# Keys cast out of PSUM by ScalarE, split by TensorE subtractions and moved to the score rows by DMA within SBUF

**Profiler page.** The page is one execution under the profiler, slowest core; times in us unless marked ns, Lnnn a source line. Parts: engine busy times, 40 slices in busy tenths (PEclk is TensorE's granted clock), DMA queues, the critical chain, the costliest instruction groups (busy, mean ns, idle before and its releaser), DMA issues.

```text
span 240.0 us, 4469 instructions
## 1 busy us (share of the span) xinstructions
PE 169.4 (71%) x1625; PEld 137.7 (57%) x1625; DVE 162.2 (68%) x423; ACT 118.8 (49%) x189; POOL 118.7 (49%) x171
## 2 busy tenths in 40 slices
PE   0000014447979989597797779797999799989994
PEld 0000002226858869375554556595879677978894
DVE  5999999993495555779782768784946633575411
ACT  0410548854575267757975956038363565431120
POOL 5089277759505135514667464067333754361242
PEclk9999999999999999979999999999999999999999
DMA  7792220000000400000000000000000000000001
GB/s 198 215 381 65 74 102 0 0 0 0 3 3 4 176 0 1 0 3 0 7 0 4 3 0 5 4 1 1 3 26 25 0 3 22 25 1 22 22 3 44
DMA packets 5668, 8.68 MB, mean 36 GB/s; under 512 B 1616, under 2 KB 5008, under 8 KB 5264
## 3 DMA queue, kind: packets, MB, share of 16 engines
q1 hardware_dynamic: 4496, 7.36, 9.3%
q10 hardware_dynamic: 1088, 1.05, 1.4%
q0 software_dynamic: 64, 0.00, 0.0%
HBM read 7.26 MB, written 1.05 MB: 35 GB/s over the span
## 4 chain that ended last, share of the span: by engine, by line
PE 47%; DVE 31%; issue 7%; ACT 7%; POOL 5%; DMA 2%; POOLq 0%; DVEq 0%; ACTq 0%
PE PS L1295 7%; PE PS L1288 7%; PE PS L1227 4%; PE PS L1070 3%; PE PS L1213 3%; PE PS L1125 3%; PE PS L1194 3%; PE PS L1191 3%; DVE negm L876 2%; PE PS L1261 2%; PE PS L1135 2%; PE PS L1115 2%; DVE xn L676 2%; POOL rstd L379 2%; PE PS L1154 2%
## 5 line engine op out<-in xcount | busy, mean ns | idle before, releaser
L488 POOL TENSOR_TENSOR g_l<-cx,g_h 128x256 fp32r<-128x256 f32 x32 | 23.7, 749 | 32.8 <-DVE g_h L968 32.8
L876 DVE TENSOR_REDUCE negm<-PS 128x2 f32<-128x512 f32 (+1 forms) x48 | 31.9, 685 | 9.6 <-PE PS L1194 8.9
L632 ACT ACTIVATE parts<-PS 128x384 f32<-128x384 f32 x64 | 28.1, 491 | 18.4 <-PE PS L1214 17.6
L353 POOL TENSOR_SCALAR_AFFINE_SELECT parts<-parts 128x256 f32<-128x256 f32 x64 | 25.0, 407 | 23.3 <-ACT parts L632 23.2
L645 ACT ACTIVATE cx<-PS 128x256 f32<-128x256 f32 x32 | 12.3, 384 | 38.1 <-PE PS L1288 30.5
L1295 PE MATMUL PS<-W_h,g_h 128*128 128x256 f32 x64 | 19.8, 310 | 2.7 <-ACT cx L645 2.4
L379 POOL TENSOR_TENSOR rstd<-vare,half_neg 128x2 f32<-128x2 f32 x12 | 10.7, 895 | 20.7 <-DVE vare L666 20.7
L968 DVE CAST g_h<-cx 128x256 fp32r<-128x256 f32 x32 | 10.9, 349 | 14.8 <-ACT cx L645 14.5
L1191 PE MATMUL PS<-caus_b,ident_b 128*128 128x256 bf16 (+1 forms) x48 | 15.2, 317 | 6.6 <-DVE negm L876 5.8
L1288 PE MATMUL PS<-wT_l,W_h 128*128 128x256 f32 x64 | 18.1, 282 | 0.0
L1288 PE MATMUL PS<-wT_h,W_h 128*128 128x256 f32 x64 | 18.0, 282 | 0.0
(11 more groups left out here) (198 smaller groups left out, 530.9 us busy)
## 6 DMA issues: line engine op xcount, KB each, us to landing
swT_s<-in_swT SPq DMA_DIRECT2D x1, 2048.0 KB, 9.0
x<-in_W1T SPq DMA_DIRECT2D x1, 1024.0 KB, 5.1
x<-in_W2T SPq DMA_DIRECT2D x1, 1024.0 KB, 4.8
out<-x SPq DMA_DIRECT2D x8, 128.0 KB, 1.8
x<-in_x ACTq DMA_DIRECT2D x2, 256.0 KB, 4.6
x<-in_x SPq DMA_DIRECT2D x2, 256.0 KB, 4.2
cx<-in_ctx SPq DMA_DIRECT2D x2, 256.0 KB, 6.4
cx<-in_ctx ACTq DMA_DIRECT2D x2, 256.0 KB, 6.6
```

The source lines that it names most:

```text
L353: return nc.gpsimd.affine_select(out=ap, in_=ap, pattern=pattern, base=base, channel_multiplier=mul, compare_op=op, fill=fill)
L488: nc.gpsimd.tensor_tensor(g_l[:, m, :], gT[:, n % 2, :], g_h[:, m, :].bitcast(F32), ALU.subtract).then_inc(g_low, 1)
L632: nc.scalar.activation(prob[:, u % NPROB, :], PS[:, 3 + u % 2, 0:S + P], ACT.Exp, scale=ATT_SCALE).then_inc(exp_done, 1)
L876: nc.vector.tensor_reduce(to, PS[:, n % 2, :].rearrange("p (h k) -> p h k", k=keys), AX.X, ALU.max, negate=True).then_inc(max_done, 1)
```

**Starting point.**

| what | value |
|---|---|
| time, median of 3 | 244.61 us (242.54 to 245.31) |
| time of the profiled execution | 242.08 us |
| its span | 240.0 us |
| PE busy | 169.4 us, 71% of the span |
| DVE busy | 162.2 us, 68% |
| ACT busy | 118.8 us, 49% |
| POOL busy | 118.7 us, 49% |
| chain that ended last, by engine | PE 47%, DVE 31%, issue 7%, ACT 7%, POOL 5%, DMA 2% |
| mean granted TensorE clock | 0.993 |

**Task.**

```python
x = x + tanh(g_xattn[0]) * (fp8(layernorm(x)) @ fp8(ctx) + mask)        # fp8: quantised and back, one scale per tensor
x = x + tanh(g_ffn[0])   * router_of_experts(layernorm(x))             # top 2 of 8 experts, gelu, w3
x = x + tanh(g_xattn[1]) * causal_attention(q=layernorm(x), k=ctx, v=ctx)   # 16 heads of 16
x = x + tanh(g_ffn[1])   * block_ffn(layernorm(x))                     # top 4 of 16 blocks, gelu
# x, ctx: (4, 256, 256) f32; mask: (4, 1, 256) f32
```

**Change tried.** The context is transposed in f32 by TensorE, once, after ScalarE has put the features in an order in which a head's feature index comes first (`kperm`). ScalarE casts the transposed keys from PSUM to bf16 (high part); TensorE multiplies that by a negated identity and so subtracts it in the same PSUM banks; the remainder is cast (middle part), subtracted, and what is left is cast (low part). All of this stands at the head of ScalarE's and TensorE's orders. Six DMAs bring the parts to the six groups of rows of `kst`, and one brings ones to its last three rows. The mask stays one row and is added in the fp8 product's banks by a matmul of one row, scaled by the product of the two scales. The key casts, remainders, transposes and copies of before are gone, as are the mask's operations on GpSimd. The load of W1, which overwrites x, waits for all first residuals and stands behind the key DMAs in SyncE's order.

```diff
         ident_b = sbuf("ident_b", [P, P], BF16)
+        ident_n = sbuf("ident_n", [P, P], BF16)
         caus_b = sbuf("caus_b", [P, P], BF16)
...
         wr_h, wr_l = (sbuf(n, [P, C, E1], F32R) for n in ("wr_h", "wr_l"))
+        with ExitStack() as before_blocks:
+            quant_m = before_blocks.enter_context(nc.sbuf_tensor("quant_m", [P, 2 * B, C * S], F32))
+            kperm = before_blocks.enter_context(nc.sbuf_tensor("kperm", [P, T, D], F32))[:]
+            mask_row = before_blocks.enter_context(nc.sbuf_tensor("mask_row", [1, B, D], F32))[:]
+            mask_scale = before_blocks.enter_context(nc.sbuf_tensor("mask_scale", [1, P], F32))[:]
+            table_first = before_blocks.enter_context(nc.sbuf_tensor("table_first", [P, 1], F32))
         W1_h, W1_l = (sbuf(n, [P, C, FF], F32R) for n in ("W1_h", "W1_l"))
...
-        parts = sbuf("parts", [P, T * H * KS], BF16)
...
+        qparts = sbuf("qparts", [P, 2 * TB * H * KQ], BF16)
+        qpart = qparts[:].rearrange("p (a t h k d) -> p a t h k d", a=2, t=TB, h=H, k=6)
+        ones_rows = qparts[0:3 * 32, 0:C * S]
+        prob = sbuf("prob", [P, NPROB, S + P])
+        kpart = prob[:].rearrange("p a s -> p (a s)").bitcast(BF16).rearrange("p (k c s) -> p k c s", k=3, c=C)
         kst = sbuf("kst", [P, H, B * S], BF16)
...
-        def key_bank(i):
-            return (2 if i < KEYS_ROUTER else 0) + i % 2
+        key_ps = PS[:, 2:6, :].rearrange("p (n c) s -> p n c s", c=C)
+        def half_keys(a, n):
+            return a[:, :, TB * S * n:TB * S * (n + 1)]
+        def key_at(h):
+            return C * (h % HC) + h // HC
...
                 sp.wait_ge(in_ctx[b], 16)
-            sp.dma_start(bias_s, mask.rearrange("b o d -> o b d").broadcast_to((P, B, D))).then_inc(in_mask, 16)
+            sp.dma_start(mask_row, mask.rearrange("b o d -> o b d")).then_inc(in_mask, 16)
             sp.dma_start(swT_s[:], swT).then_inc(in_sw, 16)
...
             sp.dma_start(wr_s[:], wrT).then_inc(in_wr, 16)
-            sp.wait_ge(xn_done, B)
-            sp.wait_ge(xb_done, B)
+            sp.wait_ge(rows_one, 1)
+            sp.dma_start(kst[KQ:KS, :, :], ones_rows).then_inc(ones_in, 16)
+            for part, groups in enumerate(((0, 3, 5), (1, 4), (2,))):
+                sp.wait_ge((kh_done, km_done, kl_done)[part], 2)
+                for k in groups:
+                    sp.dma_start(kst[HD * k:HD * (k + 1), :, :], kpart[:, part, :, :]).then_inc(key_in, 16)
+            sp.wait_ge(x1_done, B)
             sp.dma_start(raw_w, W1T.rearrange("p c n -> p (c n)")).then_inc(in_W1, 16)
...
             nc.gpsimd.memset(half_neg[:], -0.5)
+            nc.gpsimd.memset(ones_rows, 1.0).then_inc(rows_one, 1)
             nc.gpsimd.iota(iota_e[:], [[1, E1]], base=0, channel_multiplier=0, allow_small_or_imprecise_dtypes=True)
...
             nc.gpsimd.tensor_scalar(ident_b[:], ident[:], 0.0, 1.0, ALU.add, ALU.mult).then_inc(consts, 1)
+            nc.gpsimd.tensor_scalar(ident_n[:], ident[:], 0.0, -1.0, ALU.add, ALU.mult).then_inc(neg_made, 1)
             pool.dma_start(tg[:, 0:2], row(g_xattn).broadcast_to((P, 2))).then_inc(in_g, 16)
...
-            kv = kpart.rearrange("p t h k d -> p (t h) k d")
-            half = T * H // 2
-            def key_rest(n):
-                v = slice(half * n, half * (n + 1))
-                pool.wait_ge(kh_done, n + 1)
-                nc.gpsimd.tensor_tensor(heads(krest)[:, v], heads(cx[:])[:, v], kv[:, v, 0, :], ALU.subtract).then_inc(krest_done, 1)
             pool.wait_ge(stats[0], 1)
             nc.gpsimd.tensor_tensor(rstd[:, 0, :], vare[:, 0, :], half_neg[:], ALU.pow).then_inc(rstd_done[0], 1)
-            key_rest(0)
-            key_rest(1)
-            pool.wait_ge(in_mask, 16)
-            pool.wait_ge(tanh_done, 1)
-            link(nc.gpsimd.tensor_scalar(bias_s, bias_s, tg[:, 0:1], 0.0, ALU.mult, ALU.add))
-            def add_bias(b):
-                pool.wait_ge(in_x[b], 16)
-                nc.gpsimd.tensor_tensor(tiles(xb, b), tiles(x0, b), bias_s[:, b:b + 1, :].broadcast_to((P, TB, D)),
-                                        ALU.add).then_inc(xb_done, 1)
...
             for b in range(B):
-                add_bias(b)
-            for b in range(B):
                 round_ctx(b)
...
-            nc.gpsimd.memset(krow[:, :, :, KQ:KS].rearrange("p t h r -> p (t h) r"), 1.0).then_inc(kl_done, 1)
...
-            kv = kpart.rearrange("p t h k d -> p (t h) k d")
-            half = T * H // 2
+            act.wait_ge(consts, 1)
+            nc.scalar.copy(table_first[:], ident[:, 0:1])
             for b in range(B):
                 act.wait_ge(in_ctx[b], 16)
-            for n in range(2):
-                v = slice(half * n, half * (n + 1))
-                nc.scalar.copy(kv[:, v, 0, :], heads(cx[:])[:, v]).then_inc(kh_done, 1)
+                nc.scalar.copy(tiles(kperm, b).rearrange("p t (c d h) -> p (t c) h d", c=C, h=HC),
+                               tiles(cx, b).rearrange("p t (c h d) -> p (t c) h d", c=C, h=HC)).then_inc(kperm_done, 1)
+            for part, (ready, made) in enumerate(((kT_ps, kh_done), (krest_ps, km_done), (klow_ps, kl_done))):
+                for n in range(2):
+                    act.wait_ge(ready, n + 1)
+                    nc.scalar.copy(half_keys(kpart[:, part, :, :], n), key_ps[:, n, :, :]).then_inc(made, 1)
             act.wait_ge(in_g, 32)
...
-            def key_copy(i):
-                t, half = divmod(i, 2)
-                act.wait_ge(kT_ps, i + 1)
-                nc.scalar.copy(kst[0:KS, 8 * half:8 * half + 8, P * t:P * (t + 1)],
-                               PSB[0:KS, key_bank(i), :].rearrange("k (h s) -> k h s", h=8)).then_inc(kst_done_a, 1)
             scale(0)
...
             qxT_copy(1)
-            for k in (3, 5):
-                nc.scalar.copy(kv[:, :, k, :], heads(cx[:]))
-            act.wait_ge(krest_done, 2)
-            nc.scalar.copy(kv[:, :, 1, :], heads(krest))
             qxT_copy(2)
-            nc.scalar.copy(kv[:, :, 4, :], heads(krest)).then_inc(km_done, 1)
             ln_apply(x1, 1, 0).then_inc(y_done, 1)
...
             nc.scalar.copy(vaug[:, :, :, 0:HD].rearrange("p t h d -> p (t h) d"), heads(cx[:])).then_inc(vaug_done, 1)
-            key_copy(4)
-            key_copy(5)
             act.wait_ge(route_top, 1)
             nc.scalar.activation(rt_e, rt_d, ACT.Exp).then_inc(route_exp, 1)
-            key_copy(6)
-            key_copy(7)
...
             nc.vector.tensor_scalar(fscale[:], fscale[:], FP8_MAX, None, ALU.mult).then_inc(fscale_done, 1)
+            dve.wait_ge(fscale_done, 1)
             ln_apply(x0, 0, 3).then_inc(xn_done, 1)
+            nc.vector.tensor_scalar(mask_scale, ones[0:1, :], fscale[0:1, 0:1], fscale[0:1, 1:2], ALU.mult, ALU.mult).then_inc(mask_scaled, 1)
             link(nc.vector.tensor_tensor(deq[:], amaxb[:, 0:1], amaxb[:, 1:2], ALU.mult))
...
             def first_residual(b):
-                dve.wait_ge(xb_done, b + 1)
                 dve.wait_ge(xatt_ps, b + 1)
-                nc.vector.scalar_tensor_tensor(flat(tiles(x1, b)), PS[:, 2 + b, :], deq[:, 0:1], flat(tiles(xb, b)),
+                nc.vector.scalar_tensor_tensor(flat(tiles(x1, b)), PS[:, 2 + b, :], deq[:, 0:1], flat(tiles(x0, b)),
                                                ALU.mult, ALU.add).then_inc(x1_done, 1)
...
                 first_residual(b)
-            dve.wait_ge(km_done, 1)
-            kv = kpart.rearrange("p t h k d -> p (t h) k d")
-            nc.vector.tensor_tensor(kv[:, :, 2, :], heads(krest), kv[:, :, 1, :], ALU.subtract).then_inc(kl_done, 1)
-            def key_copy(i):
-                t, half = divmod(i, 2)
-                dve.wait_ge(kT_ps, i + 1)
-                nc.vector.tensor_copy(kst[0:KS, 8 * half:8 * half + 8, P * t:P * (t + 1)],
-                                      PSB[0:KS, key_bank(i), :].rearrange("k (h s) -> k h s", h=8)).then_inc(kst_done_v, 1)
-            for i in range(KEYS_ACT.start):
-                key_copy(i)
...
                 pe.wait_ge(qc_done, b + 1)
+                if b == 0:
+                    pe.wait_ge(kl_done, 2)
+                    pe.wait_ge(mask_scaled, 1)
+                    pe.wait_ge(in_mask, 16)
+                nc.tensor.matmul(PS[:, 2 + b, :].rearrange("p (t d) -> p t d", t=TB), mask_scale, mask_row[:, b:b + 1, :].broadcast_to((1, TB, D)),
+                                 start=True, stop=False, skip_group_check=True)
                 for t in range(TB):
...
                         last = nc.tensor.matmul(PS[:, 2 + b, D * t:D * (t + 1)], qxT[:, b, c, P * t:P * (t + 1)],
-                                                qc[:, TB * b + c, :], start=(c == 0), stop=(c == C - 1))
+                                                qc[:, TB * b + c, :], start=False, stop=(c == C - 1), skip_group_check=True)
                 last.then_inc(xatt_ps, 1)
...
-            def key_copied(n):
-                scalar = len([i for i in KEYS_ACT if i < n])
```

(85 more changed lines are left out.)

**Forecast.** Up to the first scaling the kernel was taken to be bound by VectorE, slowed beside GpSimd. Savings of 6.5 + 4 + 3 = 13.5 us, less 2 us given back, led to 233 us, range 228.5 to 239 us.

**Effect.** New time over old: 0.958, so faster.

The changed kernel takes 234.44 us (234.24 to 238.09, four runs) against 244.0 us (242.54 to 245.31, four runs): a ratio of 0.958, 95% interval 0.950 to 0.966. Measured again beside the experiments it took 233.73 us (233.04 to 234.78) against 244.73 us (240.61 to 246.08, seven runs), a ratio of 0.965 (0.956 to 0.974). Four of those seven runs were slow ones (244.73 to 246.08 us), and the ratio is taken over the other three (240.61 to 243.56 us), so by it the gain is 8.5 us and not the 11.0 us between the medians. The forecast was 233 us, 228.5 to 239.

The account below looks back on a forecast made before the run.

Parts of the forecast that it names:

- VectorE freed of GpSimd ahead of the scales: Up to the scale factors: five small operations about 1 us instead of 4.7, the stretch 3.4 instead of 6.5; about 6.5 us earlier.
- The new key work fits ahead of the scales: Ahead of the scales: four copies and six casts, about 1 us each on idle ScalarE, end at about 17 to 18 us.
- The mask rows on TensorE are under 1 us each and hide behind VectorE: Rounding stage, which stays: four mask rows on TensorE, under 1 us each, hidden behind VectorE.
- The router starts 4 us earlier beyond the scales: Last norm transposes and router: GpSimd's 2.67 us power no longer slowed, key transpose delays of 1.95 and 1.71 us gone; about 4 us.
- The expert stage saves 3 us: Expert stage: three pairs of key transpose groups leave TensorE, the first of them 1.22 us; about 3 us saved.
- The give-back: 2 us returned: idler TensorE may run first expert matmuls slowly; small VectorE router operations fall beside GpSimd's residual additions.
- The rival: Six 512 KB SBUF transfers delay W1 to 80 us, needed about 62: about 251 us; slower by over 1% given 0.05.

**Why the prediction was right in its total, and where its steps missed.**

**The main cause: VectorE freed of GpSimd ahead of the scales. Right.** The forecast put 6.5 of 13.5 us there. With the remainders of the keys and the mask's additions off GpSimd, the scales came at 19.81 instead of 26.72 us, 6.9 us earlier. GpSimd's two jobs alone, subtractions of the size of the key remainders and scaling and additions of the size of the mask's, put back into the changed kernel with results that nobody reads, cost 7.4 us (241.16 against 233.73 us), where the whole change gained 8.5 to 9.6 us. In the traces they bring the scales and the router 6.6 us later and the first score row 5.7 us later. The small operations slowed by the length of GpSimd's, not by a share: the same 128x8 operation took 0.17 us alone and 1.97 us beside a remainder of 2.11 us, and both ended within 0.03 us of each other. The Trainium skill, page "SBUF — State Buffer", section "SBUF: two separate sides", describes a pair of ports that VectorE, in an operation with two inputs in SBUF, and GpSimd hold for a whole instruction while "the other fully blocks"; the trace agrees, with those numbers.

**The new key work fits ahead of the scales. Nearly.** ScalarE's casts of the keys ended at 18.55 us where 17 to 18 us were forecast, and the maxima waited 0.9 us for TensorE's last subtraction, though TensorE had been taken to be idle until 20 us. ScalarE's reordering copies took 1.11 to 1.16 us each, where about 1 us was estimated.

**The mask rows on TensorE are under 1 us each and hide behind VectorE. Wrong.** Each took 2.00 us, as two instructions of 512 columns for its f32 operands, at half clock, and three of them stood on the chain between 34.9 and 44.1 us. With these four matmuls left out the first score row came 1.7 us earlier (86.39 against 88.07 us), while the time stayed the same (233.67 against 233.73 us). The step that failed is the price: it had no row of f32 with 512 columns, and it left out that this stretch ran at half clock. In the kernel before, four bf16 matmuls of 256 columns took 1.06 us there, and 1.03 us in the changed kernel at a granted clock of 0.50.

**The router starts 4 us earlier beyond the scales, with the key transposes gone from ahead of it. Wrong in size.** It started 8.5 us earlier in all, so 1.6 us beyond the 6.9. The power on GpSimd ahead of the last norms did fall from 2.67 to 0.70 us and the two groups of key transposes were gone, but they had hidden the next limits: TensorE's mask rows, and behind them ScalarE's loop of norm (0.99 us), transposes (1.13 us) and copy (0.60 us), once a batch. With the middle of the old key path (a subtraction, 128 transposes and 16 copies) put back as work that nobody reads, the router started 2.4 us later (54.50 against 52.08 us) and the first score row 3.1 us later, and the kernel took 239.49 us: 5.8 us more by the medians, on another chip, or 3.7 us by the ratios to the kernel before. So this path is the second cause of the gain. The costs of GpSimd's jobs and of this path, each put back alone, 7.4 and 3.7 to 5.8 us, add up to more than the gain, and no run puts both back, so they are not shares of it.

**The expert stage saves 3 us, and about 2 us are given back. The give-back was named, and too small.** Of its two reasons only a slower TensorE was met: VectorE's small operations of the router, feared slow beside GpSimd, took the same 0.19, 0.37 and 0.19 us as before, as GpSimd was done by then. From the first expert matmul to the first score row the kernel before needed 27.31 us, the changed one 26.55 us (26.36 us in its second trace): 0.8 to 0.95 us of the 3. The first sixteen expert matmuls, in the kernel before two lots of eight at 1.78 us or slightly more, took 6.49 us here (6.30 in the second trace), at a granted clock of 0.50 up to 67 us, which is the lower of the two levels, 1.2 GHz. The router took 3.68 instead of 3.13 us in the timelines. The key transposes had kept TensorE busy ahead of them: with that path back, the clock was at 1.00 from 56 to 72 us and eight took 1.78 us again. With 60 transposes that nobody reads in TensorE's gaps the clock was at 1.0 from 50 to 60 us and the router took 2.90 instead of 3.71 us, but TensorE ran dry once more before the experts, the clock fell, and they took 5.39 us. The Trainium skill, page "TensorE: Matmul & The Clock Gate", section "What's actually happening", names the same two levels, the lower for an array that was idle. The trace agrees in part: the clock fell to 0.50 behind TensorE's pauses, but from 30 to 40 us it stayed at 0.50 while TensorE was busy for 8.89 us.

**The sum.** At the first score row the lead over the kernel before is 8.5 us (9.1 us in the second trace), where the forecast had 11.5 us. It is 6.9 us (7.1) for the scales, 1.6 us (1.5) more at the router, less 0.7 us (0.5) up to the first expert matmul, plus 0.8 us (0.95) in the expert stage. So the scales were forecast 0.4 us too low, the router 2.4 us too high, and the part behind it, 3 us less the 2 us given back, about 0.9 us too high. The total moved by 9.6 us in the first measurement and by 8.5 us in the second. That 233 us came within 1.4 us of 234.44 us is in part luck: about 1 us of the 9.6 us is in none of the steps, and the stretch behind the first score row takes 142.9 us in the trace of before and 144.1 and 147.5 us in the two of the changed kernel.

**The rival, slow transfers of the key parts within SBUF that make the load of W1 late, did not happen. They were slow, and late for nobody.** The six of 512 KB took 11.9 to 30.0 us from issue to landing and were over by about 52 us. The load of W1 was issued behind them at 45.9 us, as it also waits for the last first residual, took 8.1 instead of 5.1 us and landed at about 54 us, 12 us ahead of its cast at 66.5 us. The keys were needed at 88.65 us.

**What to carry to other kernels.**

Where VectorE shows tiny operations of 1 to 2 us, look at what GpSimd does at that moment: work that nobody waits for can cost the engine that everyone waits for most of its length (here 10.5 us of it made the scales 6.6 us late). When work is taken off TensorE between two stages, price the next stage at the clock that TensorE will have without it, and check in the new chain which link comes up behind the one that was removed. Read the clock from the durations of known matmuls, not from the granted clock alone.

**What the runs showed of the hardware that was not expected.**

- A granted clock of 1.00 in the records doesn't prove full clock. From 40 to 56 us the kernel before shows 1.00 and, with 28 matmuls and transposes that nobody reads added at 8 to 16 us, 0.50, with the same busy times of TensorE (4.82 and 2.23 us, in 40 to 50 and 50 to 56 us) in both. The Trainium skill, page "TensorE: Matmul & The Clock Gate", section "Seeing it yourself", warns that such records have been "observed to be unreliable"; this trace agrees, with these numbers.
- A matmul over a single row is not cheap: an instruction of 1 row by 512 columns in f32 took 1.00 us on the chain at half clock, where nine of 128 rows by 256 columns, the first of the experts, took 4.21 us, 0.47 us each. So a column cost about the same with 1 row as with 128.
- The granted clock stayed low under a busy TensorE. In the changed kernel, from 30 to 40 us, TensorE was busy for 8.89 of 10 us, 6.2 us of it with three of the mask rows, and the granted clock stayed at 0.50 (length, busy us and count of PE, PEld, DVE, ACT and POOL, then the clock, DMA share and GB/s). Whether the single row is the reason is not shown.

```profile
30.00:40.00 10.00, 8.89 (x23) 2.84 (x21) 9.83 (x20) 2.27 (x4) 7.29 (x7) 0.50 1.05 117
```

- SBUF to SBUF, 3 MB onto 16 partitions at a time moved at 114 GB/s from 20 to 30 us and at 117 GB/s from 30 to 40 us, with the DMA engines shown as fully busy (share 1.05), where the 2 MB load of the router's weights took 7.8 us from issue to landing, or about 269 GB/s (2.1 MB / 7.8 us).
